# Where the first row tile is turned, and where the stores of keys and values are awaited, in a fused cross-attention and feed-forward kernel

## The edit

The banks `pa` and `pb` are allocated around both stages, and the first stage uses them in the place of its upper four banks. The 16 transposes of the first row tile are issued at the end of the first stage's TensorE stream, into these banks. ScalarE's wait for the landing of the stores of keys and values leaves the end of the first stage; SyncE now waits for the stores of keys ahead of the loads of keys, and for all stores ahead of the loads of values. VectorE's small preparations (`nmax`, `nmax_t`, `ident_r`, `pick`) come after its four remainders `x_l`, behind a wait for all stores, and TensorE waits for `pick` and for GpSimd's fill of the value tiles one step later.

```diff
@@ part1
-        ps = [ctx.enter_context(nc.psum_tensor(f"p1_{i}", [P, 512], F32)) for i in range(8)]
+        ps = [ctx.enter_context(nc.psum_tensor(f"p1_{i}", [P, 512], F32)) for i in range(4)]
+        ps += [t[n][:, i, :] for n in ("pa", "pb") for i in range(2)]
...
                 store_values(2 * B - 1)
-                for i in range(4):
-                    act.wait_ge(kv_out[i], 32 * (PAIRS + 2 * B) // 4)
...
                     last.then_inc(v_mm, 1)
+                pe.wait_ge(t["xn_ready"], TT)
+                for c in range(DC):
+                    for j in range(TT):
+                        last = nc.tensor.transpose(ps[4 + c][:, j * P:(j + 1) * P], t["xa"][:, j, c::DC], ident[:, :])
+                    last.then_inc(t["xt_done"], 1)
@@ part2, SyncE
+                for i in range(4):
+                    sp.wait_ge(t["kv_out"][i], 32 * PAIRS // 4)
                 for half in range(2):
                     load_k(0, half)
                 load_x(1)
+                for i in range(4):
+                    sp.wait_ge(t["kv_out"][i], 32 * (PAIRS + 2 * B) // 4)
                 for half in range(2):
                     load_v(0, half)
@@ part2, TensorE
-                for c in range(DC):
-                    first_transposes(c)
-                pe.wait_ge(pick_set, 2)
-                pe.wait_ge(v_set, 2)
                 pe.wait_ge(xl_done, DC)
 
                 for m in range(-2, STEPS - 2):
                     a, c, e = 2 * m, 2 * m + 2, 2 * m + 4
+                    if m == -1:
+                        pe.wait_ge(pick_set, 2)
+                        pe.wait_ge(v_set, 2)
@@ part2, VectorE
-                nc.vector.memset(nmax[:, :, :].bitcast(F32), 0.0).then_inc(nmax_set, 1)
-                nc.vector.memset(nmax_t[:, :].bitcast(F32), 0.0).then_inc(nmax_set, 1)
-                nc.vector.tensor_copy(ident_r[:, :], ident[:, :]).then_inc(nmax_set, 1)
-                dve.wait_ge(nmax_set, 3)
-                for h in range(2):
-                    r = slice(h * DH, (h + 1) * DH)
-                    ones_at = ident[r, h * DH:h * DH + GROUP]
-                    nc.vector.tensor_copy(pick[r, :, :], ones_at.unsqueeze(2).broadcast_to([DH, GROUP, KEYS])).then_inc(pick_set, 1)
...
                 for c in range(DC):
                     first_x_lo(c)
+                for i in range(4):
+                    dve.wait_ge(t["kv_out"][i], 32 * (PAIRS + 2 * B) // 4)
+                (the same preparations)
```

More of the change, by code:

```diff
@@ L155, in part1 @@
         v_mm, v_f, v_hi, v_lo = sem("v_mm"), sem("v_f"), sem("v_hi"), sem("v_lo")
-        kv_out = [sem(f"kv_out{i}") for i in range(4)]
+        kv_out = t["kv_out"]
         statistics, rsqrt_seed, rstd_newton, normalise = norm_stages(nc, t)
@@ L221, in _ @@
                     act.wait_ge(ctx_t, c + 1)
-                    nc.scalar.activation(c_h[:, c, :], ps[4 + c][:, :], ACT.Identity).then_inc(c_hi, 1)
+                    nc.scalar.activation(c_h[:, c, :], ps[4 + c], ACT.Identity).then_inc(c_hi, 1)
                 weight_hi(1)
@@ L292, in _ @@
                     dve.wait_ge(c_hi, c + 1)
-                    nc.vector.tensor_tensor(c_l[:, c, :], ps[4 + c][:, :], c_h[:, c, :], ALU.subtract).then_inc(c_lo, 1)
+                    nc.vector.tensor_tensor(c_l[:, c, :], ps[4 + c], c_h[:, c, :], ALU.subtract).then_inc(c_lo, 1)
                 weight_lo(1)
@@ L415, in part2 @@
         pu = [two_banks("pu0"), two_banks("pu1")]
-        pa, pb = two_banks("pa"), two_banks("pb")
+        pa, pb = t["pa"], t["pb"]
         k_in, v_in = ([sem(f"{n}{i}") for i in range(2)] for n in ("k_in", "v_in"))
@@ L567, in _ @@
             def _(pe):
[L568 to L573, removed]
                 def query(u):
@@ L962, in _ @@
                     first_x_lo(c)
+                for i in range(4):
+                    dve.wait_ge(t["kv_out"][i], 32 * (PAIRS + 2 * B) // 4)
+                nc.vector.memset(nmax[:, :, :].bitcast(F32), 0.0).then_inc(nmax_set, 1)
+                nc.vector.memset(nmax_t[:, :].bitcast(F32), 0.0).then_inc(nmax_set, 1)
+                nc.vector.tensor_copy(ident_r[:, :], ident[:, :]).then_inc(nmax_set, 1)
+                dve.wait_ge(nmax_set, 3)
+                for h in range(2):
+                    r = slice(h * DH, (h + 1) * DH)
+                    ones_at = ident[r, h * DH:h * DH + GROUP]
+                    nc.vector.tensor_copy(pick[r, :, :], ones_at.unsqueeze(2).broadcast_to([DH, GROUP, KEYS])).then_inc(pick_set, 1)
                 for m in range(-2, STEPS - 2):
@@ L1444, in build @@
             t[n] = c.enter_context(nc.semaphore(n))
+        t["kv_out"] = [c.enter_context(nc.semaphore(f"kv_out{i}")) for i in range(4)]
         with ExitStack() as c2:
@@ L1451, in build @@
                      bq_col=sb2("bq_col", [P, PAIRS]), bo_row=sb2("bo_row", [P, D]), mask_bias=sb2("mask_bias", [P, B]))
+            for n in ("pa", "pb"):
+                t[n] = c2.enter_context(nc.psum_tensor(n, [P, 2, 512], F32))
             part1(nc, t, d)
```

## The program it belongs to

```python
x = x + attention(_layernorm(x), ctx, ctx, mask, Wq, bq, Wk, bk, Wv, bv, Wo, bo)   # 16 heads of 64
x = x + channel_mix(_layernorm(x), W_r, W_k, W_v, mu_r, mu_k)

qw = (q_in @ Wq + bq).reshape(B, M, 16, 64)
kw = (k_in @ Wk + bk).reshape(B, N, 16, 64)
vw = (v_in @ Wv + bv).reshape(B, N, 16, 64)
a = softmax(where(mask, einsum('bmhd,bnhd->bhmn', qw, kw) / 8, -inf))
o = einsum('bhmn,bnhd->bmhd', a, vw).reshape(B, M, 1024) @ Wo + bo
```

## Baseline

| | |
|---|---|
| time, median of 3 runs | 1767.55 us (1766.15 to 1767.97) |
| profiled execution: its time, its span | 1766.04 us, 1764.2 us |
| TensorE matmul busy | 1716.4 us, 97% of the span |
| VectorE, ScalarE, GpSimd busy | 78%, 62%, 49% |
| chain that ended last: TensorE, VectorE | 82%, 8% |
| granted TensorE clock, 56 to 61 us | 1.00 |
| 66 to 68, 68 to 70, 70 to 72 us | 0.50, 0.50, 0.62 |
| 78 to 80, 80 to 82, 82 to 84 us | 1.00, 0.94, 0.50 |
| median time to landing of the last stores of values | 2.4 us |

### Profiler output for the unedited kernel

The page is one execution under the profiler, slowest core; times in us unless marked ns, Lnnn a source line. Parts: engine busy times, 40 slices in busy tenths (PEclk is TensorE's granted clock), DMA queues, the critical chain, the costliest instruction groups (busy, mean ns, idle before and its releaser), DMA issues.

```text
span 1764.2 us, 23585 instructions
## 1 busy us (share of the span) xinstructions
PE 1716.4 (97%) x8752; PEld 1382.4 (78%) x8752; DVE 1375.2 (78%) x2063; ACT 1085.6 (62%) x1614; POOL 857.2 (49%) x668
## 2 busy tenths in 40 slices
PE   7789999999999999999999999998999999999999
PEld 6567887888888887888888888877788888888887
DVE  5668878888887888788788878777687687677673
ACT  5276766676677677666766776666455455555542
POOL 4236555656656565656566565643233233233332
PEclk9889999999999999999999999999999999999999
DMA  9622133243123241231342222223544444444421
GB/s 325 222 72 72 60 85 96 72 120 96 49 72 91 78 120 67 77 96 48 100 131 57 72 86 60 70 72 107 123 131 117 144 119 120 144 119 120 119 72 48
DMA packets 162658, 178.69 MB, mean 101 GB/s; under 512 B 25712, under 2 KB 95728, under 8 KB 162544
## 3 DMA queue, kind: packets, MB, share of 16 engines
q1 hardware_dynamic: 156896, 168.79, 33.5%
q10 hardware_dynamic: 5648, 8.39, 1.3%
HBM read 103.76 MB, written 73.40 MB: 100 GB/s over the span
## 4 chain that ended last, share of the span: by engine, by line
PE 82%; DVE 8%; ACT 2%; issue 1%; DMA 1%; POOL 1%; SPq 0%; DVEq 0%; ACTq 0%
PE pb L60 9%; PE pb L61 9%; PE pb L62 9%; PE pa L60 7%; PE pu L62 6%; PE pu L61 6%; PE pu L60 6%; PE pa L61 6%; PE pa L62 6%; PE pu L615 6%; PE pu L628 3%; PE pu L626 3%; PE pu L625 3%; PE pa L594 2%; DVE res L945 1%
## 5 line engine op out<-in xcount | busy, mean ns | idle before, releaser
L854 POOL TENSOR_TENSOR e_l<-e,e_h 128x512 fp32r<-128x512 f32 x256 | 323.8, 1299 | 133.7 <-ACT e_h L770 133.7
L858 POOL TENSOR_TENSOR o_l<-o,o_h 128x512 fp32r<-128x512 f32 x128 | 165.4, 1293 | 271.2 <-DVE res L945 213.4
L60 PE MATMUL pa<-x_h,wq_h 128*128 128x512 f32 x512 | 209.7, 409 | 3.8 <-DVE x_l L920 1.6
L60 PE MATMUL pb<-wo_h,o_h 128*128 128x512 f32 x504 | 202.8, 402 | 0.2 <-DVE nmax L935 0.2
L61 PE MATMUL pa<-x_l,wq_h 128*128 128x512 f32 x512 | 202.5, 396 | 0.0
L62 PE MATMUL pa<-x_h,wq_l 128*128 128x512 f32 x512 | 202.2, 395 | 0.0
L61 PE MATMUL pb<-wo_l,o_h 128*128 128x512 f32 x504 | 199.4, 396 | 0.0
L62 PE MATMUL pb<-wo_h,o_l 128*128 128x512 f32 x504 | 199.0, 395 | 0.0
L770 ACT ACTIVATE e<-pu,mask_bias 128x1024 f32<-128x1024 f32 x128 | 142.8, 1116 | 52.6 <-PE pu L615 52.6
L929 DVE SCALAR_TENSOR_TENSOR q_l<-pa,bq_col,q_h 128x512 fp32r<-128x512 f32 x128 | 96.1, 751 | 100.6 <-ACT q_h L755 98.6
L785 ACT ACTIVATE o_h<-o 128x512 fp32r<-128x512 f32 x128 | 80.1, 626 | 123.1 <-DVE o L948 122.5
(11 more groups left out here) (195 smaller groups left out, 4650.8 us busy)
## 6 DMA issues: line engine op xcount, KB each, us to landing
rows_q<-xn_scratch SPq DMA_DIRECT2D x120, 256.0 KB, 5.1
rows<-in_x_dram SPq DMA_DIRECT2D x16, 1024.0 KB, 8.1
xr<-in_x_dram SPq DMA_DIRECT2D x64, 256.0 KB, 2.7
x_scratch<-xr SPq DMA_DIRECT2D x64, 256.0 KB, 2.1
xn_scratch<-rows SPq DMA_DIRECT2D x15, 1024.0 KB, 4.3
xn_scratch<-xn SPq DMA_DIRECT2D x15, 1024.0 KB, 4.3
out_dram<-res SPq DMA_DIRECT2D x15, 1024.0 KB, 5.3
x<-x_scratch SPq DMA_DIRECT2D x12, 1024.0 KB, 8.2
```

The source lines that it names most:

```text
L60: nc.tensor.matmul(out, w_h, x_h, start=first, stop=False)
L854: nc.gpsimd.tensor_tensor(e_l[:, s % 2, h, :], e32[:, s % 2, h, :], e_h[:, s % 2, h, :], ALU.subtract).then_inc(el_done, 1)
L858: nc.gpsimd.tensor_tensor(o_l[:, s % PAIRS, :], o32[:, s % PAIRS, :], o_h[:, s % PAIRS, :], ALU.subtract).then_inc(ol_done, 1)
```

## A guess before measuring

TensorE, busy 97% of the span, was taken as the bound, so idle time removed at its start counts: 2.7 us at the guard scores, 5.3 if the clock holds, 4.1 taken. Forecast 1763.4 us, 1760.8 to 1767.0 in 8 of 10 cases.

## Timing with the edit

About level: a run takes 0.18% less time than it did.

| | before | after |
|---|---|---|
| time, median of 22 runs each | 1767.89 us (1764.07 to 1769.95) | 1764.08 us (1762.04 to 1767.66) |
| ratio to before, 95% interval | | 0.9982 (0.9976 to 0.9988) |
| profiled execution: its time, its span | 1766.04 us, 1764.2 us | 1766.28 us, 1764.5 us |

The change makes the kernel 0.18% faster; 0.0018 of 1767.9 us is 3.2 us. The two medians lie 3.8 us apart; gains are counted here by the ratio, since it has an interval. The two profiled executions do not show it by their spans: the one of before was 1.9 us under its kernel's median, the one of after 2.2 us over it. So the spans are of no use here, and the places have to be read.

What follows compares the result with a forecast made beforehand.

Steps and rivals of the forecast that it cites:

- The barrier was to come 1.9 us earlier: Between the stages: without the wait for the last store's landing, the second stage begins near 66.2 us, 1.9 us earlier.
- The first query was to come 3.5 us earlier: Start of second stage: transposes move into idle time, splits start at once; first query projection near 69.8 us, 3.5 earlier.
- What ends last was to be the load of the second row tile: Ahead of the guard scores: tile landed near 76.9 us, queries end near 77.0, guard scores near 79.0, gain 2.7 us.
- The way to slower: Second tile's load lands later among key and value loads, clock stays low for the longer cold start: 1771.5 us.
- the clock behind the guard scores: Up to 88.5 us, low clock cost some 2.6 us; idle gap shrinks to about 2 us, so the clock may hold.
- two outcomes, 2.7 and 5.3: Whole gain: 5.3 us if the clock holds behind the guard scores, 2.7 us if not; 4.1 us taken between.
- within 0.2%: Whole kernel: time after the change within 0.2% of before, chance 0.42.
- faster by over 0.2%: Whole kernel: time after the change more than 0.2% below before, chance 0.54.
- The moved preparations: VectorE, second stage: about 2.4 us of preparations fit into its wait for the first query; later steps only shift.

## Review

### Why the prediction was right, and where it missed

**The main cause.** The change makes the kernel 3.2 us faster (ratio 0.9982, 0.9976 to 0.9988) because TensorE's first dependent work of the second stage, the guard scores, starts 2.9 us earlier: 15.05 us after the start of the first stage's last remainder (VectorE's last work there) instead of 17.94. TensorE is busy 97% of the span in both kernels, so what its start gains should be kept. That last step is argued: from the guard scores to the end the eight kernels traced took 1682.2 to 1685.0 us for the same instructions, one profile each, so that single traces cannot show it, and the times of many runs have to. Each half of the change gains on its own: with the stores awaited only at the loads that need them, and the transposes at their old place, the kernel took 0.9987 of the time of before (0.9979 to 0.9996), with the transposes moved and the old wait kept 0.9989 (0.9981 to 0.9998).

**A part of it goes with the clock.** The mean granted clock was 0.9889 over 33 runs of the kernel before and 0.9900 over 22 runs of the kernel after, on the same chip. That is worth at most 1.9 us (an estimate: the difference times the span). Among runs with a recorded clock of 0.990 the medians are 1766.24 us before (7 runs) and 1764.01 us after (14 runs), 2.2 us apart. So some 2.2 us of the gain are there at an equal clock, and some 1 us comes with a higher one; the clock is recorded to 0.001 only, which makes the split coarse. The profiled run of before is one of those at 0.990, so the pair of profiles does not show this part. Why the clock is higher is not shown.

**The barrier was to come 1.9 us earlier.** It came 2.3 us earlier: without ScalarE's wait for the landing of the last stores the second stage began 2.07 us after the last remainder instead of 4.38. Putting that wait back brought the 4.4 us back. The waits did not go away, they went to the loads that need the data. The Trainium skill, "DMA: Bandwidth & Descriptors", section "Two DMAs through the same engine are not ordered", says that a dependent DMA has to be issued behind a wait for the first one's semaphore; the change keeps that, and the trace shows that it costs little at its new place: SyncE issued the first load of values 0.7 us after that of the tile, against 0.4 us before.

**The first query was to come 3.5 us earlier.** Measured 4.4 us (5.25 instead of 9.61): the transposes ran at full clock in time in which TensorE had been idle, and both splits of the tile followed the barrier at once.

**What ends last was to be the load of the second row tile, with the queries just in time behind it, and the gain at the guard scores 2.7 us.** Right, 2.9 us. The way to slower that the prediction named, a load that lands later among those of keys and values, showed only in part: from issue to landing the load took 8.5 us instead of 7.9, but it was issued 3.6 us earlier. The statistics of the second tile waited 1.13 us for the load, and the last q_h came 0.36 us ahead of the time at which it would have delayed the remainder (its end at 78.17, the remainder's start at 78.53). With TensorE kept busy by 26 extra products through the change of stages the queries ended 2.0 us earlier and the guard scores only 0.35 us; with the load issued ahead of the keys as well, they started 1.75 us earlier.

**The term that was mis-sized is the clock behind the guard scores.** The prediction put about 1.4 of some 2.6 us on the chance that the shorter idle gap ahead of the guard scores (2.6 us before, 2.0 us after) would keep the clock at 2.4 GHz, and so forecast 4.1 us in all. In the profiled run it did not keep it: the clock fell at 80.8 us, 1.4 us behind the start of the guard scores, and stayed at 1.2 GHz for 6.8 us, as it had before. The term is 0 in this trace. It was even a little below: from the guard scores to the 601st product the kernel after took 75.9 us and that of before 75.1. Over all runs the clock gave about 1 us, by the split above, and whether it did so at this place is not known. The forecast of 4.1 us without the term is 2.7 us, beside the measured 3.2 us; 1763.4 us were forecast and 1764.08 measured. Since 4.1 us was a value between two outcomes, 2.7 and 5.3, its nearness to the measured time is in part luck. The measured 0.18% (its interval reaches from 0.12 to 0.24%) also falls within 0.2%, the case that was given 0.42, and not in "faster by over 0.2%", which was given 0.54. The Trainium skill, "TensorE: Matmul & The Clock Gate", section "Why this matters for your kernels", advises against idle gaps between groups of matmuls, since the clock falls back to its lower level. The trace agrees in its direction: with the 26 extra products in the gap between the stages the next 24 queries ran at 0.23 us each, and without them the first 10 took 0.44 us each.

**The moved preparations were to cost nothing.** Right: VectorE ran them from 69.63 to 71.2 us, in time in which it would have waited for the first q_h, which it took up at 75.45.

**Why the two profiles have the same span, although the times differ.** In this pair the guard scores' 2.9 us shrink by 0.7 us, since the first stage happened to be longer in the execution of after; by 0.8 us up to the 601st product; and by 1.6 us in the feed-forward stage, whose code is the same. There, 500 products take 115.9 us in the trace of before and 116.3 us in that of after. The banks shared over both stages are not the cause: of six other kernels that have them, four went at 115.9 and two at 116.3. What sets this pace from one execution to the next is open; VectorE's remainder `a_l` has another mean duration with it (810 to 829 ns in the five kernels at 115.9 us, 868 to 915 ns in the three at 116.3), in the page of after:

```profile
L1382 DVE TENSOR_TENSOR a_l<-a,a_h 128x512 fp32r<-128x512 f32 x64 | 55.5, 868 | 97.9 <-ACT a_h L1255 97.7
```

and in the page of the kernel with only the waits moved, which has the same banks and went at 115.9 us:

```profile
L1381 DVE TENSOR_TENSOR a_l<-a,a_h 128x512 fp32r<-128x512 f32 x64 | 51.8, 810 | 102.0 <-ACT a_h L1254 102.0
```

### What to carry to other kernels

Where two stages are divided by a barrier, look for waits in front of it that only one later load needs (here 2.3 us) and for work behind it whose inputs were ready before (here the transposes, in idle time of the same engine). Then ask which gate is next: here a load and a row of half-clock products lay 0.36 us apart, so that removing one gave 0.3 us and removing both 1.75 us. With a change of 0.2%, judge by many runs of the whole and by distances from a common event in the traces, never by the spans of one pair of profiles.

### What the runs showed of the hardware

How long the clock stayed at its lower level differed between kernels that did nearly the same. The low stretch behind the start of the guard scores took 6.8 us in the kernel before, in that after and in the one with 14 extra products and the load in the first stage, and 3.4 us in the ones with only the waits moved, with only the transposes moved, with 14 extra products alone and with both gates moved (26 extra products, the tile's load ahead of the keys). The way from the guard scores to the 601st product (extra ones not counted) was 75.1 to 75.9 us in the first group and 73.5 to 74.1 us in the second. With 26 extra products and the load in its old place the stretch of 6.8 us began 1.5 us ahead of the guard scores, and the way took 74.0 us. The difference is as much as half of the whole effect studied here.

Runs of one kernel differ by 5 to 6 us, and the granted clock goes with it: of 33 runs of the kernel before, the twelve at a mean clock of 0.988 had a median of 1768.5 us and the seven at 0.990 one of 1766.2 us. The profile that stands for this kernel is one at 0.990 and was 1.9 us faster than its median. Which stretches were low in the other runs is not known, for each kernel has one profile.

Moving a 1 MB load ahead of a barrier delayed the 256 KB stores that were under way: their median time to landing was 4.5 to 5.5 us instead of 2.1 to 2.7 in the kernel after.
